# ScalarE's order in the queries' step: the high half of O and the next image's inputs

## The edit

In ScalarE's queries' step the high half of O, which was taken behind the next image's inputs, is now taken ahead of them. Nothing else in the kernel differs.

```diff
@@ -1367,10 +1367,10 @@
                     planes(b + 2, u + 1)
                 if live(p - 1) or keys and p == 1 or keys_end and p == 0:
                     sixths(n - 1, 1 - p)
+                if live(p - 3):
+                    high_out(b, u - 2 + p, 1 - p)
                 if nxt:
                     attn_input(b + 1, u - 3, p)
-                if live(p - 3):
-                    high_out(b, u - 2 + p, 1 - p)
                 if conv and p == 0 and 1 <= u <= GROUPS:
                     shift(b + 2, u - 1)
                 if live(p - 1):
```

## The computation

```python
# layer 0: grouped 3x3 convolution, kernels rotated by angles computed from the image
x = x + _L0_conv_ref(_gn(x), ...)      # feat * sigmoid(...)
# layer 1: linear attention with 8 heads, on the group-normed result
x = x + _L1_conv_ref(_gn(x), ...)
...
q = relu(xt @ Wq.T + bq) + 1e-06, scaled; k likewise; both cubed, their norms kept
z = 1.0 / (q . sum(k) + 1e-06)
kv_state = einsum('bjc,bjd->bcd', k, v)
out = einsum('bic,bcd->bid', q, kv_state) * z[..., None] + depthwise_5x5(v)
out = out @ Wproj.T + bproj
```

## Where the time went without the edit

| | before |
|---|---|
| time, median of 3 runs | 3854.89 us (3844.72 to 3858.24) |
| the profiled execution | 3851.68 us, span 3849.9 us |
| busy: TensorE / VectorE / ScalarE / GpSimd | 91% / 71% / 69% / 42% |
| chain that ended last: TensorE / VectorE / ScalarE | 74% / 9% / 7% |
| a queries' step with a convolution, start of output to start of output | 7.29 us (2030.64 to 2037.93) |

### Profiler output for the unedited kernel

One profiled execution on the slowest core, in us unless ns is written; L12 is line 12 of the kernel. 1 busy time (PEld: TensorE's weight loads), 2 busy tenths in 40 slices (PEclk: granted clock), 3 DMA queues, 4 the chain that ended last, 5 costly groups with the idle time before them and its releaser, 6 DMA issues.

```text
span 3849.9 us, 94623 instructions
## 1 busy us (share of the span) xinstructions
PE 3517.2 (91%) x27988; PEld 2858.2 (74%) x27988; DVE 2751.7 (71%) x6715; ACT 2660.8 (69%) x7096; POOL 1597.7 (42%) x1557
## 2 busy tenths in 40 slices
PE   1669999999999999999999999999999999999897
PEld 1248787777877778787877878777787777778786
DVE  7776776767677676777767677676768767575747
ACT  2357777776777677777767777776677777677775
POOL 5551543615355361544526254361525436250402
PEclk9889999999999999999999999999999999999999
DMA  6652634436363453635446263443626344360302
GB/s 218 221 173 75 192 113 141 141 116 185 94 182 105 144 162 96 189 112 161 119 128 185 84 190 112 146 139 113 197 76 185 111 143 131 96 186 9 110 12 78
DMA packets 560057, 516.59 MB, mean 134 GB/s; under 512 B 97600, under 2 KB 491968, under 8 KB 559552
## 3 DMA queue, kind: packets, MB, share of 16 engines
q1 hardware_dynamic: 555200, 508.99, 43.8%
q10 hardware_dynamic: 4352, 1.57, 0.2%
HBM read 351.06 MB, written 134.22 MB: 126 GB/s over the span
## 4 chain that ended last, share of the span: by engine, by line
PE 74%; DVE 9%; ACT 7%; issue 6%; DMA 1%; POOL 1%; SPq 1%; DVEq 0%; ACTq 0%; POOLq 0%
PE F L1541 15%; PE SM L1524 15%; PE VAB L1541 7%; PE F L1580 6%; PE PP L1632 6%; PE VAB L1580 6%; PE T L1552 5%; PE VAB L1610 5%; PE T L1601 2%; PE F L1543 2%; ACT K L1308 2%; PE T L1620 2%; PE VAB L1543 1%; DVE F L996 1%; DVE K L1002 1%
## 5 line engine op out<-in xcount | busy, mean ns | idle before, releaser
L1541 PE MATMUL F<-WQ,XHL 128*128 128x256 f16 x6144 | 826.2, 276 | 27.6 <-ACT V L1345 19.1
L661 POOL TENSOR_TENSOR XR<-XR,V 128x512 f32<-128x512 f32 x256 | 325.9, 1273 | 911.9 <-DVE XR L1057 911.9
L636 POOL TENSOR_TENSOR SL<-PL,SL 128x1122 f16<-128x1122 f32 x112 | 259.8, 2320 | 1039.4 <-DVE SL L970 1039.4
L1541 PEld LDWEIGHTS F<-WQ,XHL 128*128 128x128 f16 (+1 forms) x6144 | 604.6, 99 | 107.3 <-issue 33.9
L1314 ACT ACTIVATE K<-K,SCAL 128x256 f32<-128x256 f32 x1024 | 513.1, 505 | 228.6 <-DVE K L1002 228.2
L1308 ACT ACTIVATE K<-F,SCAL 128x256 f32<-128x256 f32 x1024 | 474.7, 469 | 254.5 <-DVE F L996 251.3
L1524 PE MATMUL SM<-SL,BD 128*128 128x512 f16 x2688 | 634.9, 385 | 0.0
L1002 DVE TENSOR_TENSOR K<-K,F 128x512 f32<-128x512 f32 x512 | 350.5, 685 | 261.0 <-PE T L1552 140.4
L1524 PEld LDWEIGHTS SM<-SL,BD 128*128 128x128 f16 x2688 | 261.0, 97 | 284.2
L996 DVE TENSOR_TENSOR F<-F,FL 128x512 f32<-128x512 f32 x512 | 353.9, 691 | 164.5 <-PE F L1543 158.5
L1632 PE MATMUL PP<-XR,WP 128*128 128x256 f16 x3072 | 380.4, 274 | 48.9 <-DVE XR L1075 48.9
(11 more groups left out here) (202 smaller groups left out, 6843.4 us busy)
## 6 DMA issues: line engine op xcount, KB each, us to landing
XR<-xr SPq DMA_DIRECT2D x132, 512.0 KB, 5.2
U<-x SPq DMA_DIRECT2D x256, 256.0 KB, 3.6
XR<-x SPq DMA_DIRECT2D x256, 256.0 KB, 3.8
out<-XR SPq DMA_DIRECT2D x256, 256.0 KB, 3.5
PL<-xp SPq DMA_DIRECT2D x112, 561.0 KB, 3.8
RX<-xr SPq DMA_DIRECT2D x118, 512.0 KB, 3.8
x<-RX SPq DMA_DIRECT2D x448, 128.0 KB, 2.6
BD<-RX SPq DMA_DIRECT2D x240, 96.0 KB, 2.2
```

The source lines that it names most:

```text
L661: g_.tensor_tensor(o, o, fm, ALU.add).then_inc(o_rdy, 2)
L1541: t_.matmul(o, XHL[:, xa, h, at], WQ[:, wa, h, c0:c0 + C], start=(k == 0), stop=False)
```

## Measured

The kernel needs nearly the same time, 0.34% less.

| | before | after |
|---|---|---|
| time, median of 10 runs each | 3852.78 us (3844.72 to 3858.24) | 3837.89 us (3834.05 to 3842.47) |
| ratio of after to before | | 0.9966, 95% interval 0.9958 to 0.9974 |
| the profiled execution | 3851.68 us, span 3849.9 us | 3842.47 us, span 3840.7 us |
| a queries' step with a convolution | 7.29 us | 7.28 us |

The change makes the kernel 14.9 us faster; by the interval it is 10 to 16 us. The profiled execution of after is the longest of its ten, so its span understates the gain: its part ahead of the first image took 4.3 us more (first matmul of line 1667 at 269.08 us, before at 264.75), where the change touches nothing.

What follows compares the result with a forecast made beforehand. The prediction took TensorE to bound the queries' steps with a convolution, and expected gains only at image ends: 10.5 us from 15 shorter waits plus about 4 us from the clock, giving 3841 us, range 3829 to 3852.

Steps and rivals of the forecast that it cites:

- The first term: Last queries' step of 15 of the 16 images: high half, low half and output each come 0.70 us earlier, 10.5 us.
- the many steps with a convolution give nothing: Queries' steps with a later image's convolution: TensorE bounds them at 7.28 us without a gap, so the swap is off the path.
- the step before the last gives nothing: Step before an image's last: GpSimd's addition to O keeps VectorE from the low half, so the 0.70 us of waiting stays.
- Image 14: Its whole query stage has no convolution and the same pattern as the step before the last; nothing expected from it.
- The clock term: Image ends: a gap of 1.6 us instead of 2.3 may avoid or shorten the clock's drop; half a chance, about 4 us.
- What the prediction feared: Inputs' 0.67 us delay reaches U's last reload and ScalarE's first V copies: about 0.9 us net at 15 seams, 3868 us; slower 0.04.

## Looking back

### Why the prediction was right, and which term was read wrongly

**Main cause.** At the end of 15 of the 16 images, the last output projection on TensorE waits for the low half of O, which waits for ScalarE's high half. Taking the high half ahead of the 0.80 us input instruction shortens that wait by 0.70 us: in the traces TensorE's wait for the low half fell from 48.9 to 38.3 us, by 10.6 us. With the new order in the last step alone the kernel took 3840.79 us against 3854.81, about the whole gain; with it in every step but the last, 3857.46 us, none. The change itself gave 3837.89 against 3852.78 us, 14.9 us less. The rest of the gain goes with TensorE's granted clock, which rose with the same step: its mean was 0.983 to 0.986 in the runs of after and 0.979 to 0.982 in those of before.

**The first term, 15 x 0.70 = 10.5 us, was right** in size and place for the wait: the distance between the last two outputs fell from 5.74 to 5.04 us at nearly every image end (10.6 us over the traces). It was not the same as time, though. From the first image on, the trace is 13.5 us shorter; TensorE's idle time fell by 5.3 us and the busy time of its same matmuls by 8.2 us. Of the 10.6 us, 4.7 came back as idle time ahead of the next image's first matmul, where TensorE returns to the head of its loop over the images (18.9 us before, 23.6 after). Most of that is the clock too: three slow last outputs of before had used up this idle time (0.49 to 0.68 us there, against 1.90 in the mean at the nine ends in the loop where the output was fast); after the change none is slow, and the mean is 1.97 us.

**That the many steps with a convolution give nothing was right.** From the end of the last depthwise matmul to the start of the last output but one, an image took 120.31 us before and 120.36 after.

**That the step before the last gives nothing was right.** The wait of 0.70 us stayed at 0.71. The prediction had the time at which VectorE comes free, but not what holds it: VectorE's 128 x 2 multiplication, in order ahead of the low half, takes 0.71 us beside GpSimd's addition and 0.16 where that is over or all but over. Image 14, whose steps have the same pattern throughout, took 96.75 us for the same stretch before and 96.82 after.

**The clock term, about 4 us, was near in size, but its reasoning was wrong.** The prediction said that a halved clock costs roughly 1.6 us at an image's end, seen in an output that took 2.54 us instead of 1.48, and that a shorter gap might keep it away. That output was one of only four of 15 with a slow start of this kind. At nine other ends the clock fell later, in the first keys of the next image, behind a second idle time of up to 2.2 us at the head of TensorE's loop. After the change no last output is slow, but ten stretches of halved clock, of about 1.7 us of lost clock each, stand behind the loop's head, so at the image ends 13 stretches became 10. Elsewhere, most often at the start of the depthwise stage some 60 us into an image, 16 became 12, which the prediction did not consider. What all of it is worth can be estimated from the traces: 8.2 us less busy time, minus the 3.9 us of idle time that the three slow outputs had used up, leaves about 4 us. That a shorter wait is what raises the clock is not borne out. With the wait 0.70 us longer than before the mean granted clock of the runs was 0.9815, and with it 1.16 us shorter than after the change 0.9823; both lie above the 0.9800 of before and below the 0.9840 of after. So that the clock term came out near its size was luck, and why the clock rose stays open.

The Trainium skill, TensorE: Matmul & The Clock Gate, section "What's actually happening", says that the clock has only two levels and depends on how busy TensorE has been. By that rule, the traces agree: at the image ends, groups of the same six matmuls take 0.82 us or 1.46 to 1.48 us, with values between where a group straddles the step, and the slow ones stand behind the idle times. Not every such idle time brings one: at three of the twelve ends in the loop the trace of after has no halved stretch.

**What the prediction feared did not come.** The inputs, now 0.67 us later, were to delay the last reload of U, and thereby ScalarE's first copies of V. ScalarE's waits for U rose only from 24.0 to 26.0 us in 20 times, and TensorE's waits for the low half of V were 5.3 us before and 5.2 after. The path is real, however: with the high half taken ahead of the two squares as well, ScalarE's waits for U rose to 34.2 us and TensorE waited for V at three more image ends.

**What was assumed in the experiments and fell:** that time follows this wait one to one. A wait 0.70 us longer than before (both inputs ahead of the high half) cost 2.0 us in the whole kernel, at most 6.6 by its interval, not 10.5. A wait 1.16 us shorter than the change's (the high half ahead of the squares too) gave 16.0 us in total, against 14.0 for the new order in the last step alone in the same comparison, not 16 us more. In the first case the image ends grew by 7.0 us over the trace instead of 10.6, as slow outputs used up idle time at the loop's head, and fewer halved stretches elsewhere (9 for 16) gave about that much back. In the second case the idle time at the loop's head grew from 23.6 to 30.8 us over 12 images. Where the code of the next image follows without a return to the loop's head (the last three), the last output is followed by the next image's first matmul in 2.94 us if the clock holds, in the looped ones in 4.6 us or more; so this idle time is read as that of the return. It was not tried with the loop unrolled, and the three ends without a return passed on only 0.14 us of the 1.16, as TensorE then waited for the copies of V.

### What to carry to other kernels

Where two engines work at their own pace in a steady step, an order that looks indifferent there can set the time where the pipeline drains: look at the last steps of each stage, and count how often they occur. An instruction whose result nobody needs soon goes behind one that a chain of three engines waits for. Before pricing the next microsecond of such a wait, look at what idles behind it: of 1.16 us less waiting, 0.24 reached the next image here, as the idle time at the loop's head grew and, where there was no return, TensorE waited for the copies of V. And split the measured gain into TensorE's busy and idle time before giving it to the wait: a small change of order moved 8.2 us of busy time in the traces, with the same matmuls.

### What the runs showed of the hardware that was not expected

- A change in one step at an image's end moved the granted clock of the whole run, from a mean of 0.980 to 0.984, and halved stretches came and went far from that step. With both inputs ahead of the high half, 15 stretches stood at the image ends instead of 13, and 9 elsewhere instead of 16.
- A halved stretch costs less where idle time follows it: an output of 2.66 us instead of 1.48 was followed by 0.85 us of idle time, where fast outputs have 1.6 to 2.2.
- TensorE idles 1.6 us in the mean (18.9 us in 12 waits, up to 2.2) between an image's last matmul and the first of the next, where the engine returns to its loop's head, with nothing that the profile shows to wait for. Moving the last output 1.87 us earlier lengthened this idle time to up to 3.0 us; slow outputs shortened it, to 0.19 us at the least.
- A VectorE multiplication of two columns takes 0.71 us instead of 0.16 beside a GpSimd addition, and it holds up whatever stands behind it in VectorE's order. A reciprocal of the same size, with one input, takes 0.15 us beside the same addition.
